# Expert stage: down product as three float32r products, shares and targets of four tiles at once

### What does this kernel compute?

```python
def _sparse_path(x, router_w, ew1, ew2, ew3, moe_norm_w):   # D = 256, E = 8, K = 2, EH = 256
    b, s, d = x.shape
    xt = x.reshape(-1, d)
    probs = jax.nn.softmax(xt @ router_w, axis=-1)
    topw, topi = jax.lax.top_k(probs, K)
    g = jax.nn.silu(jnp.einsum('td,edh->eth', xt, ew1)) * jnp.einsum('td,edh->eth', xt, ew3)
    eo = jnp.einsum('eth,ehd->ted', g, ew2)
    sel = jnp.take_along_axis(eo, topi[:, :, None], axis=1)
    moe_out = jnp.sum(topw[:, :, None] * sel, axis=1).reshape(b, s, d)
    return rmsnorm(moe_out, moe_norm_w)
...
h = _L0_tok_ref(x, ...)
h = h + _L0_attn_ref(_layernorm(h), ...)
h = h + _L0_ffn_ref(_layernorm(h), ...)      # dense_out + sparse_out
```

### What does the change do?

The down product `mhidT` x `wd` was one float32 product for each of two chunks; it becomes three float32r products for each (high x high, high x low, low x high), in the manner of the up products. For that VectorE makes `mhidT_low` (what ScalarE's rounding to `mhidT` left out) for every tile, and in the last half of the first phase ScalarE makes `wd` and GpSimd `wd_low` from `wd_whole`, which is loaded right behind `wu_whole`. The small work on shares and targets, formerly five VectorE instructions a tile, is now made for four tiles at once in three steps, one a beat; one copy a tile of the target row stays on VectorE, and the copy of a tile's `meta` columns moves to ScalarE, for tile b+3 in beat b. Some buffers move in SBUF to make room.

```diff
--- before.py
+++ after.py
@@ -91,15 +91,14 @@
         convw = s1("convw", [P, XC, D])
         h0 = s1("h0", [P, T, D])
         nT = s1("nT", [P, C, GT])
-        n, qE, kT, v = [], [], [], []
+        n0 = s1("n0", [P, T, D])
+        qE, kT, v = [], [], []
         for a in range(2):
-
-            nx = s1(f"n{a}", [P, T, SENT if a else D])
-            n.append(nx[:, :, 0:D])
             qE.append(s1(f"qE{a}", [P, C, 2 * T, 2, SLOT]))
             kT.append(s1(f"kT{a}", [P, T, C, P]))
             v.append(s1(f"v{a}", [P, T, H, 2, VW]))
-        attnw = s1("attnw", [P, 8, C, D])
+            if a == 0:
+                attnw = s1("attnw", [P, 8, C, D])
         router = s1("router", [P, C, E])
         kM = s1("kM", [P, 2, C, 2, RR, SLOT])
         scores = s1("scores", [P, C * R, 2, SLOT])
@@ -107,6 +106,8 @@
         pT = s1("pT", [P, C, R * P])
         o = s1("o", [P, T, 2, P])
         oT = s1("oT", [P, 2, GT])
+        nx = s1("n1", [P, T, SENT])
+        n = [n0, nx[:, :, 0:D]]
 
         w13 = s1("w13", [P, 2, C, FF], F32R)
         w13_whole = beneath("w13_whole", [P, 2, C, FF])
@@ -165,27 +166,30 @@
 
         wu_whole = beneath("wu_whole", [P, E, C, 2 * D])
         wu_low = s2("wu_low", [P, E, C, 2 * D], F32R)
+        zero = s2("zero", [P, SENT])
+        mjunk = beneath("mjunk", [P, 2, T, D])
+        wd_whole = beneath("wd_whole", [P, E, C, D])
+        wd_low = s2("wd_low", [P, E, C, D], F32R)
         m = s2("m", [P, 4, SENT])
-        zero = s2("zero", [P, SENT])
-
-        wd = s2("wd", [P, E, C, D])
         wu = s2("wu", [P, E, C, 2 * D], F32R)
+        wd = s2("wd", [P, E, C, D], F32R)
         mT = s2("mT", [P, 2, C, P], F32R)
         mT_low = s2("mT_low", [P, 2, C, P], F32R)
         mgate = s2("mgate", [P, 2, D])
         mup = s2("mup", [P, 2, D])
         mhid = s2("mhid", [P, 2, D])
-        mhidT = s2("mhidT", [P, 2, C, P])
+        mhidT = s2("mhidT", [P, 2, C, P], F32R)
+        mhidT_low = s2("mhidT_low", [P, 2, C, P], F32R)
         z = s2("z", [P, 4, D])
         zg = s2("zg", [P, AHEAD_G, T, 2, D])
         meta = s2("meta", [P, NT, SENT - D])
-        parts = s2("parts", [P, 2, 2])
-        portion = s2("portion", [P, 2])
+        parts = s2("parts", [P, 4, 4])
+        portion = s2("portion", [P, NT])
+        targets = s2("targets", [P, NT])
         target = s2("target", [P, 4], U32)
         zfence = s2("zfence", [P, 1])
         moe2 = s2("moe2", [P, 2, T, D])
         my = s2("my", [P, G * T, D])
-        mjunk = s2("mjunk", [P, 2, T, D])
         mss = s2("mss", [P, G, T])
         mms = s2("mms", [P, G, T])
         mrms = s2("mrms", [P, G, T])
...
@@ -284,6 +288,9 @@
 
         def real(t):
             return not isinstance(t, int) or 0 <= t < NT
+
+        def col(t):
+            return slice(t, t + 1) if isinstance(t, int) else bass.ds(t, 1)
 
 
         @block.sync
@@ -323,6 +330,7 @@
             sp.wait_ge(s_lge, G)
             sp.wait_ge(s_rstd, G * 3)
             sp.dma_start(wu_whole[:], ew13_in).then_inc(s_wu, 16)
+            sp.dma_start(wd_whole[:], ew2_in).then_inc(s_wd, 16)
 
 
             sp.wait_ge(s_zero, 1)
@@ -338,7 +346,6 @@
                 return sp.value_load(tiles[0:1, 0, bass.ds(t, 1)], min_val=0, max_val=ROWS - P)
 
             attention_ended(sp)
-            sp.dma_start(wd[:], ew2_in).then_inc(s_wd, 16)
             y_rows = y_mid.rearrange("g j p i -> (g j) p i")
             for t in range(4):
                 sp.dma_start(m[:, t, :], sent[bass.ds(row(t), P), :]).then_inc(s_m[t], 16)
@@ -468,6 +475,9 @@
                         pool.wait_ge(s_high, e + 1)
                         pool.tensor_tensor(wu_low[:, e, :, :], wu_whole[:, e, :, :], wu[:, e, :, :].bitcast(F32),
                                            ALU.subtract).then_inc(s_low, 1)
+                        pool.wait_ge(s_wd_high, e + 1)
+                        pool.tensor_tensor(wd_low[:, e, :, :], wd_whole[:, e, :, :], wd[:, e, :, :].bitcast(F32),
+                                           ALU.subtract).then_inc(s_wd_low, 1)
                 if ga is not None:
                     power(ga, 2)
                 if gb is not None:
@@ -568,6 +578,8 @@
 
                     act.wait_ge(s_wu, 16)
                     act.activation(wu[:, i, :, :], wu_whole[:, i, :, :], ACT.Copy).then_inc(s_high, 1)
+                    act.wait_ge(s_wd, 16)
+                    act.activation(wd[:, i, :, :], wd_whole[:, i, :, :], ACT.Copy).then_inc(s_wd_high, 1)
 
             def squares(g, k):
                 for j in range(T):
@@ -645,7 +657,7 @@
                     if not isinstance(b, int) or b >= 7:
                         act.wait_ge(s_back[k], quarter(b - 7, k))
                     act.wait_ge(s_portion, b - 2)
-                    act.activation(z[:, k, :], ps[:, 6 + q, 0:D], ACT.Identity, scale=portion[:, q:q + 1], bias=0.0)\
+                    act.activation(z[:, k, :], ps[:, 6 + q, 0:D], ACT.Identity, scale=portion[:, col(b - 3)], bias=0.0)\
                        .then_inc(s_z, 1)
                 if real(b - 2):
                     act.wait_ge(s_mhT_ps, b - 1)
@@ -659,6 +671,11 @@
                         act.wait_ge(s_mup_ps, b)
                     act.activation(mT[:, 1 - r, :, :].rearrange("p c k -> p (c k)"), ps[:, 2 + 1 - r, 0:D], ACT.Copy)\
                        .then_inc(s_mT, 1)
+                for n in (range(3) if isinstance(b, int) and b < 0 else (b + 3,)):
+                    if real(n):
+                        k = n if isinstance(n, int) and b < 0 else (four + 3) % 4
+                        act.wait_ge(s_m[k], quarter(n, k))
+                        act.activation(meta[:, col(n), :], m[:, k, ID:SENT], ACT.Copy).then_inc(s_meta, 1)
                 if real(b):
                     act.wait_ge(s_mup_ps, b + 1)
                     if not isinstance(b, int) or b >= 2:
@@ -1003,7 +1020,7 @@
             def turn_mhid(t, r):
                 pe.wait_ge(s_mhid, t + 1)
                 if not isinstance(t, int) or t >= 2:
-                    pe.wait_ge(s_mhT, t - 1)
+                    pe.wait_ge(s_mhT_low, t - 1)
                 else:
                     pe.wait_ge(s_hid, G * UD)
                 for c in range(C):
@@ -1011,15 +1028,20 @@
                 mm.then_inc(s_mhT_ps, 1)
 
             def mdown(t, r, e):
-                pe.wait_ge(s_mhT, t + 1)
                 if not isinstance(t, int) or t >= 2:
                     pe.wait_ge(s_z, t - 1)
                 else:
                     pe.wait_ge(s_rt, PRIME + G * 2)
-                    pe.wait_ge(s_wd, 16)
+                    pe.wait_ge(s_wd_low, E)
+                to = ps[:, 6 + r, 0:D]
+                high, low = (lambda c, w=w: w[:, bass.ds(e, 1), c, :].rearrange("p e i -> p (e i)") for w in (wd, wd_low))
+                pe.wait_ge(s_mhT, t + 1)
                 for c in range(C):
-                    mm = pe.matmul(ps[:, 6 + r, 0:D], mhidT[:, r, c, :], wd[:, bass.ds(e, 1), c, :].rearrange("p e i -> p (e i)"),
-                                   start=(c == 0), stop=(c == C - 1))
+                    pe.matmul(to, mhidT[:, r, c, :], high(c), start=(c == 0), stop=False)
+                    pe.matmul(to, mhidT[:, r, c, :], low(c), start=False, stop=False)
+                pe.wait_ge(s_mhT_low, t + 1)
+                for c in range(C):
+                    mm = pe.matmul(to, mhidT_low[:, r, c, :], high(c), start=False, stop=(c == C - 1))
                 mm.then_inc(s_mdown, 1)
 
             def beat(b, four):
@@ -1401,18 +1423,36 @@
 
             attention_ended(dve)
 
-            def at(t):
-                return slice(t, t + 1) if isinstance(t, int) else bass.ds(t, 1)
-
-            def number(t):
-                return tilesf[:, 1, at(t)]
+            def shares(t, step):
+
+                four = slice(t, t + 4) if isinstance(t, int) else bass.ds(t, 4)
+                if step == 0:
+                    dve.wait_ge(s_meta, t + 4)
+                    for k, op in ((0, ALU.is_equal), (1, ALU.not_equal)):
+                        ins = dve.tensor_tensor(parts[:, k, :], meta[:, four, 1], tilesf[:, 1, four], op)
+                    ins.then_inc(s_parts, 2)
+                elif step == 1:
+                    dve.wait_ge(s_parts, t + 2)
+                    for k in range(2):
+                        ins = dve.tensor_tensor(parts[:, 2 + k, :], parts[:, k, :], meta[:, four, 2 + k], ALU.mult)
+                    ins.then_inc(s_parts, 2)
+                else:
+                    dve.wait_ge(s_parts, t + 4)
+                    dve.tensor_tensor(targets[:, four], parts[:, 1, :], meta[:, four, 0], ALU.add)
+                    dve.tensor_tensor(portion[:, four], parts[:, 2, :], parts[:, 3, :], ALU.add).then_inc(s_portion, 4)
 
             def beat(b, four):
                 r = four % 2
+                if real(b - 2):
+
+                    dve.wait_ge(s_mhT, b - 1)
+                    if not isinstance(b, int) or b >= 4:
+                        dve.wait_ge(s_mdown, b - 3)
```

(28 more changed lines are left out.)

### What did one profiled run look like?

One profiled execution on the slowest core, in us unless ns is written; L12 is line 12 of the kernel. 1 busy time (PEld: TensorE's weight loads), 2 busy tenths in 40 slices (PEclk: granted clock), 3 DMA queues, 4 the chain that ended last, 5 costly groups with the idle time before them and its releaser, 6 DMA issues.

```text
span 1328.9 us, 23301 instructions
## 1 busy us (share of the span) xinstructions
PE 1186.9 (89%) x7616; PEld 895.8 (67%) x7617; DVE 706.2 (53%) x1754; ACT 439.0 (33%) x931; POOL 386.9 (29%) x428
## 2 busy tenths in 40 slices
PE   3878999899989998998999899989977899999966
PEld 2546677677767776776677677767756677777742
DVE  3425744764475357445644754474445366666626
ACT  0413323332433233223323322433232244444423
POOL 1401413150314023221503150323115523333433
PEclk8869999899989998999999899989986999999988
DMA  7001000000000000000000000000033133333346
GB/s 279 1 0 33 9 25 16 32 32 0 16 32 32 0 30 18 32 16 32 20 12 16 32 32 0 16 0 32 0 143 100 52 106 104 108 106 109 115 158 236
DMA packets 38910, 70.82 MB, mean 53 GB/s; under 512 B 6174, under 2 KB 28513, under 8 KB 36961
## 3 DMA queue, kind: packets, MB, share of 16 engines
q1 hardware_dynamic: 27456, 46.19, 10.6%
q0 software_dynamic: 6672, 17.45, 3.5%
q10 hardware_dynamic: 4752, 6.82, 1.4%
HBM read 44.00 MB, written 27.48 MB: 54 GB/s over the span
## 4 chain that ended last, share of the span: by engine, by line
PE 73%; DVE 13%; ACT 7%; issue 4%; DMA 1%; POOL 1%; DVEq 0%; ACTq 0%; POOLq 0%; SPq 0%
PE ps L702 20%; PE ps L860 7%; PE ps L798 5%; PE ps L851 5%; PE ps L781 5%; PE ps L1021 5%; PE ps L813 4%; PE ps L852 4%; PE ps L853 4%; PE ps L1063 2%; PE ps L998 2%; PE ps L1000 2%; PE ps L999 2%; PE ps L772 2%; DVE scores L1133 2%
## 5 line engine op out<-in xcount | busy, mean ns | idle before, releaser
L1160 DVE SCALAR_TENSOR_TENSOR gate<-gate,ps 128x512 f32<-128x512 f32 x64 | 44.0, 687 | 182.3 <-ACT gate L566 182.3
L396 POOL TENSOR_TENSOR vare<-mv,epsv 128x4 f32<-128x4 f32 x24 | 4.8, 200 | 441.2 <-DVE mv L1112 441.2
L527 ACT ACTIVATE pT<-ps 128x512 f32<-128x512 f32 x128 | 76.4, 597 | 166.5 <-PE ps L798 166.5
L702 PE MATMUL ps<-nT,attnw 128*128 128x512 f32 x256 | 119.6, 617 | 7.0 <-ACT nT L532 7.0
L860 PE MATMUL ps<-w,hidT 128*128 128x256 f32 x512 | 124.0, 385 | 0.4 <-DVE hidT L1164 0.4
L1131 DVE TENSOR_REDUCE mx<-ps 128x16 f32<-128x1024 f32 x64 | 78.2, 1223 | 73.7 <-PE ps L781 73.7
L851 PE MATMUL ps<-hdT,w 128*128 128x512 f32 x256 | 109.8, 429 | 7.0 <-DVE hdT_low L1361 4.1
L415 POOL TENSOR_TENSOR kM<-kT,colv 128x512 f32<-128x512 f32 x64 | 65.9, 1041 | 156.9 <-DVE kT L1151 75.1
L798 PE MATMUL ps<-ident,probs 128*128 128x128 f32 x512 | 83.3, 286 | 30.3 <-ACT pT L527 12.4
L520 ACT ACTIVATE probs<-scores 128x1024 f32<-128x1024 f32 x64 | 67.7, 1057 | 119.9 <-DVE scores L1133 119.9
L860 PEld LDWEIGHTS ps<-w,hidT 128*128 128x128 f32 x512 | 94.2, 190 | 14.4 <-DVE hidT L1164 0.8
(11 more groups left out here) (154 smaller groups left out, 2306.6 us busy)
## 6 DMA issues: line engine op xcount, KB each, us to landing
m<-sent SPq DMA_DIRECT2D x72, 130.0 KB, 2.1
xT<-in_x SPq DMA_DIRECT2D x32, 256.0 KB, 4.0
zg<-back SPq DMA_DIRECT2D x8, 1024.0 KB, 6.4
wu_whole<-in_ew SPq DMA_DIRECT2D x1, 4096.0 KB, 12.7
my<-y_mid SPq DMA_DIRECT2D x32, 128.0 KB, 2.5
out<-my ACTq DMA_DIRECT2D x16, 252.0 KB
y_mid<-y SPq DMA_DIRECT2D x7, 512.0 KB, 2.9
attnw<-in_attn_w ACTq DMA_DIRECT2D x1, 2048.0 KB, 11.3
```

What stands on the lines that cost most here:

```text
L527: act.activation(pT[:, c, :], ps[:, 2, :], ACT.Copy).then_inc(s_pT_a, 1)
L702: mm = pe.matmul(dst, left(c), right(c), start=(c == 0), stop=(c == chunks - 1))
```

### What were the times without the change?

| | us |
|---|---|
| Time before, median of 3 runs | 1329.13 (1328.52 to 1331.1) |
| Profiled execution, its own time | 1330.78 |
| Its span in the profile | 1328.9 |
| TensorE busy | 1186.9 (89%) |
| VectorE busy | 706.2 (53%) |
| ScalarE busy | 439.0 (33%) |
| GpSimd busy | 386.9 (29%) |

### Did it help?

Faster: a run takes 1.6% less time than it did.

The changed kernel takes 1310.02 us (median of 4 runs, 1305.38 to 1310.45), the kernel before 1329.95 us beside it: a ratio of 0.9843, 95% interval 0.9818 to 0.9868, about 20 us less.

The account below looks back on a forecast made before the run. TensorE was taken to set the pace in the expert stage, busy 38.51 of 40 us. The sum was 1329.1 - 7 (shorter product) - 3 (waits) + 1 (start and drain), about 1320 us, range 1310 to 1335.

Parts of the forecast that it names:

- the 3 us for the waits of the down product: Expert stage: every other down product waits 0.29 us for mhidT, about 5 us in all; early portions save 3 us.
- The term for the product itself, 7 us: TensorE's down product: six float32r products take 0.76 us instead of 0.86, 0.10 less a tile, 7 us in all.
- The rival of the forecast: Down product: unhidden weight loads, 0.17 us a product, 11.5 us more, kernel about 1338 us; slower was given 0.18.
- the sum's 1 us for the stage's start and end: Expert stage's start and drain: mhidT_low adds some tenths in the drain, say 1 us with the start.
- the new parts of `wd` fit in the last half: Last half: new weight parts add half to those made; GpSimd busy 23.57 of 40 us, ScalarE 14.46; they fit.
- VectorE's sum of work hardly changed: Expert stage: VectorE, busy 26.42 of 40 us, gains one operation a tile and loses as much in small ones.

### Why the direction was right and the size wrong

The forecast was 1320 us, 10 less than before; measured were 1310.02, 20 less, at the very end of the range of 1310 to 1335. It put 7 us on the shorter down product and 3 us on waits that the early shares take away. By the length of the expert stage the shares gave 17.8 us and the product 3.2.

- **The main cause: in the kernel before, the down product stood at the end of a chain through ScalarE and VectorE that was longer than TensorE's own work, and the shares were a link of it.** Tanh, two gating steps, parts, portion, `z`, `mhidT`: 3.37 us from the last up product of a beat to the second down product after it, where TensorE had 2.92 us of work. With only the parts and the portion moved to the head of VectorE's beat in the kernel before, instruction for instruction the same, it took 1312.77 us instead of 1331.02. With the whole new scheme of shares and the old float32 product it took 1308.8 us, and the stage 205.0 us instead of 222.8.
- **The step that failed: the 3 us for the waits of the down product.** It should have been about 18. The wait was read from the idle time that the profile gives, 0.29 us each, 4.3 us in 200. It was also said to come at every other down product, where the kernel before has 15 such waits in 200 us, about one in four. But a matmul record of the up product is 0.39 us long, while the next product can start 0.23 us after it starts; idle time counts only from the record's end. From start to start the distance was 0.68 us instead of 0.23, so 0.45 us were lost, not 0.29. A second distance of 0.61 us in each round, at the loop's head, has no engine as its releaser and was left out; it closed as well. And a product that starts late takes longer: the down product took 0.96 us in three tiles of four, and 0.86 in the one that I had read. In sum the distances from up to down products were 1.79 us in a round of four tiles and are 0.97 with the shares early, and 0.19 us go from the down products: 1.01 us a round, 18 us over 72 tiles.
- **The term for the product itself, 7 us: the price of a product was nearly right, but less than a third of the saving arrives.** Six float32r products of 256 columns start 0.118 us apart (I had estimated 0.127) and take 0.71 us, 0.15 less than the four float32 records of before, so 0.60 us a round and 11 us over the stage. The Trainium skill, "TensorE: Matmul & The Clock Gate", section "Back-to-back issue gap", gives 262 cycles for the isolated gap at 256 columns, which at 2.4 GHz is an estimate of 109 ns; the trace has 118 ns. The Trainium skill, "FP8 and Floating Point Precision", section "TensorE Precision Notes", says that a true float32 product makes four passes through the array. Four times those 109 ns is 0.44 us, an estimate; a float32 product of 256 columns takes 0.43 us here, so the trace agrees. Between the round with the shares alone and the round of the changed kernel the down products differ by 0.63 us and the rounds by 0.24 (10.94 against 10.70): 0.39 us come back as a longer distance at the loop's head (0.65 instead of 0.26). The stage is 3.2 us shorter than with the shares alone (201.8 and 205.0 us). In the medians, 1310.02 and 1308.8 us, this is hidden by the granted clock of the first phase; executions at a mean of 0.948 or 0.949 took 1305.38 and 1308.22 to 1308.87. Where the shares stay as they were, the float32r product alone makes the kernel slower, 1334.65 us against 1331.02: the chain doesn't get shorter, TensorE waits for it longer, and VectorE has one more operation of 0.42 us.
- **The rival of the forecast, weight loads that don't hide behind so few columns and make a product cost 0.17 us, is out:** products with a load each start 0.118 us apart.
- **What held:** the sum's 1 us for the stage's start and end fits (a round is 1.23 us shorter, which over 18 rounds would be 22 us, and the stage gives 21), the new parts of `wd` fit in the last half (its rounds of products start 4.54 us apart with and without them), VectorE's sum of work hardly changed (26.42 and 26.56 us of 40), and TensorE had no clock to gain in the stage (granted 1.00 in the window from 1140 to 1180 us before and after).

The direction came out because both halves together shorten the stage. The term for the waits was 15 us too small and that for the product 4 us too large; that one made up for a part of the other is luck. A reader of the sum alone would have kept the float32r product and thought little of the shares, and would have lost 4 us instead of winning 20.

What stays open is why TensorE's read of the expert numbers, once a round at the loop's head, costs 0.4 us more a round behind float32r products than behind float32 ones. With the read moved behind the fourth tile's down product the distance goes from the loop's head (0.23 us) and comes up where the read is put. That TensorE's instructions run less far ahead of its array when the products are short is a guess that no run tested; `mhidT_low`, which VectorE now makes ahead of `mT_low`, is another. Nor was it tried to make the shares one beat earlier still. They are ready only at the end of VectorE's beat, and once in four tiles `z` waits 1.3 us for them; with the read moved, TensorE then stands still for that too (3.10 us of chain against 2.77 us of work), and the kernel took 1319.34 us.

### What carries over to other kernels?

In a pipeline where the engines serve each other once a beat, add up the chain from a product to the product that needs its result through the queues of the other engines, small instructions included, and set it against the busy engine's own work in the same span; if the chain is longer, work that hangs in it without need (here 0.5 us of shares, wanted a beat later) is worth more than a faster product. Read what a wait costs from the starts of neighbouring records, in the beat with the wait and in one without, not from the idle time: here the idle time showed 0.29 us of 0.45. And try each half of a change alone: here one half gave 18 of the 21 us, and the other, which gives 3 on top of it, lost 4 by itself.

### What did the runs show that I had not expected?

- A float32 down product of the kernel before takes 0.86 us where it starts 0.23 us after the last up product, and 0.96 us where it starts 0.25 us or more after it; a float32r one takes 0.71 us at 0.23, and 0.81 at 0.6. So a late start costs 0.10 us more than the distance shows, however short the pause.
- TensorE's read of seven numbers from SBUF, once a round, costs 0.4 to 0.55 us of standing still in each of the two places where it was put in the changed kernel, and a second read right behind it under 0.05 us.
- Two executions of nearly the same first phase differ by 4.3 us with the granted clock of the first 120 us (0.89 or 0.83), which is more than the 3.2 us that the float32r product gives in the stage.
